# A fused attention and gated-recurrence kernel: a first load held back, and the instruction order of four engines redone

**Profile.** One profiled execution on the slowest core, in us unless ns is written; L12 is line 12 of the kernel. 1 busy time (PEld: TensorE's weight loads), 2 busy tenths in 40 slices (PEclk: granted clock), 3 DMA queues, 4 the chain that ended last, 5 costly groups with the idle time before them and its releaser, 6 DMA issues.

```text
span 107.9 us, 1910 instructions
## 1 busy us (share of the span) xinstructions
PE 98.9 (92%) x636; PEld 87.0 (81%) x636; DVE 74.6 (69%) x194; ACT 50.1 (46%) x107; POOL 33.5 (31%) x60
## 2 busy tenths in 40 slices
PE   6957999999699999999999899999999999999940
PEld 7656879988798986888788689899988888899930
DVE  0144678799997849999808699886890301988980
ACT  5021982765228956524457692263250604542540
POOL 5000607729275084673404202230040310000440
PEclk9999999999999999999999999999999999999999
DMA  3999989820000000000000000000002000331055
GB/s 43 289 407 417 422 273 349 270 79 0 0 6 3 0 0 3 0 0 0 0 6 0 0 0 0 0 9 0 0 0 97 0 0 6 113 130 49 0 194 194
DMA packets 5001, 9.06 MB, mean 84 GB/s; under 512 B 384, under 2 KB 3328, under 8 KB 4864
## 3 DMA queue, kind: packets, MB, share of 16 engines
q1 hardware_dynamic: 4576, 7.64, 20.3%
q10 hardware_dynamic: 416, 1.31, 3.5%
HBM read 6.85 MB, written 2.10 MB: 83 GB/s over the span
## 4 chain that ended last, share of the span: by engine, by line
PE 73%; DVE 12%; DMA 7%; issue 2%; ACT 1%; POOL 1%; SPq 1%; DVEq 0%; POOLq 0%; ACTq 0%
PE p_ring L1026 30%; PE p_ring L1078 10%; PE p_ring L1105 9%; DMA XX<-xx 7%; PE p_ring L1087 5%; PE p_scores L951 4%; PE p_slab L1004 3%; DVE H L666 2%; PE p_probsT L969 1%; DVE X L759 1%; PE p_slab L994 1%; PE p_scores L1129 1%; PE p_slab L993 1%; PE p_slab L1129 1%; DVE st L600 1%
## 5 line engine op out<-in xcount | busy, mean ns | idle before, releaser
L447 ACT ACTIVATE gate<-p_ring,bias 128x512 f32<-128x512 f32 x24 | 16.3, 692 | 21.8 <-PE p_ring L1087 15.2
L1026 PE MATMUL p_ring<-HT_hi,W_hi 128*128 128x512 f32 (+1 forms) x56 | 16.0, 370 | 0.0
L1026 PE MATMUL p_ring<-HT_lo,W_hi 128*128 128x512 f32 (+1 forms) x56 | 15.8, 369 | 0.0
L1026 PE MATMUL p_ring<-HT_hi,W_lo 128*128 128x512 f32 (+1 forms) x56 | 15.4, 364 | 0.0
L1026 PEld LDWEIGHTS p_ring<-HT_hi,W_lo 128*128 128x128 f32 x56 | 9.8, 189 | 1.7
L1026 PEld LDWEIGHTS p_ring<-HT_lo,W_hi 128*128 128x128 f32 x56 | 9.6, 189 | 1.7 <-DVE HT_lo L672 0.4
L1026 PEld LDWEIGHTS p_ring<-HT_hi,W_hi 128*128 128x128 f32 x56 | 9.3, 189 | 1.3 <-issue 0.2
L335 POOL TENSOR_TENSOR U_lo<-U,U_hi 128x256 fp32r<-128x256 f32 x8 | 6.0, 771 | 12.0 <-ACT U_hi L471 7.4
L694 DVE SCALAR_TENSOR_TENSOR add<-gate 128x512 f32<-128x512 f32 x8 | 5.5, 685 | 5.9 <-ACT gate L447 5.9
L433 ACT CAST HT_hi<-p_slab 128x512 fp32r<-128x512 f32 x8 | 4.6, 596 | 7.5 <-PE p_slab L1004 7.5
L462 ACT ACTIVATE head<-head 128x512 f32<-128x512 f32 (+1 forms) x10 | 5.4, 545 | 5.0 <-DVE head L734 3.6
(11 more groups left out here) (146 smaller groups left out, 234.4 us busy)
## 6 DMA issues: line engine op xcount, KB each, us to landing
XX<-xx SPq DMA_DIRECT2D x1, 1024.0 KB, 11.3
X<-x SPq DMA_DIRECT2D x2, 512.0 KB, 8.9
XX<-xT SPq DMA_DIRECT2D x2, 512.0 KB, 4.9
U<-uT ACTq DMA_DIRECT2D x1, 768.0 KB, 9.2
W<-wT SPq DMA_DIRECT2D x1, 768.0 KB, 9.5
out<-XX SPq DMA_DIRECT2D x3, 256.0 KB, 2.2
out<-X SPq DMA_DIRECT2D x3, 256.0 KB, 2.2
XX<-xx ACTq DMA_DIRECT2D x1, 512.0 KB, 4.9
```

The source lines that it names most:

```text
L447: nc.scalar.activation(gate[:, q, oc], p_ring[n % RING][:], ACT.Tanh, bias=bias[:, c:c + 1], scale=1.0 if q == 2 else 0.5).then_inc(s_act, 1)
L1026: last = mm(bank[:, half(h)], w[:, k, q, oc * P:(oc + 1) * P], ht[:, STEPS * g + t, k, half(h)], start=(start and k == 0), stop=(stop and ...
```

**Timings so far.**

| what | value |
|---|---|
| time, median of 3 | 109.52 us (109.39 to 110.02) |
| the profiled execution: its time, its span | 109.62 us, 107.9 us |
| TensorE busy in the span | 98.9 us (92%) |
| VectorE, ScalarE, GpSimd busy | 74.6 us, 50.1 us, 33.5 us |
| chain that ended last, by engine | PE 73%, DVE 12%, DMA 7%, issue 2% |
| DMA 5.4 to 13.5 us after the start | 407 to 422 GB/s |
| ScalarE's first load (512 KB) issued at | 0.95 us, 4.9 us to land |
| first x tile on SyncE's queue (512 KB) issued at | 1.70 us, 7.9 us to land |
| second slab's x (1024 KB) issued at | 2.82 us, 11.3 us to land |

**Reference program.**

```python
def xattn(proj_p, proj_q, W, b):
    trans_q = einsum('bqh,oh->bqo', proj_q, W) + b
    att_norm = softmax(einsum('bph,bqh->bpq', proj_p, trans_q), axis=-1)
    att_vec = einsum('bpq,bqh->bph', att_norm, proj_q)
    return relu(einsum('bph,oh->bpo', att_vec, W) + b)

def ffn(x, wf, uf, bf, wi, ui, bi, wc, uc, bc, wo, uo, bo, in_c):
    c = broadcast(in_c, (1024, 256))
    for xt in x:                       # two steps
        ft = sigmoid(xt @ wf.T + c @ uf.T + bf)
        it = sigmoid(xt @ wi.T + c @ ui.T + bi)
        gt = tanh(xt @ wc.T + c @ uc.T + bc)
        c = ft * c + it * gt
    return tanh(einsum('tbi,oi->tbo', x, wo) + c @ uo.T + bo)

x = x + xattn(layernorm(x), ctx, W, b)
x = x + ffn(layernorm(x), ...)
```

**Patch.** ScalarE waits for its first exponential before it issues its two loads. The list of steps is rewritten on TensorE, VectorE, ScalarE and GpSimd. VectorE's normalise is split into three steps (reciprocal, normalise, normalise_again), and its layernorm is one tile at a time where it was two, so that they can be placed one by one. The sum b_c is taken before the statistics of x; W_c's products come before those of the raw weights; t_hi, t_lo and the mixed copy come later; the fills number 24 as before, and 36 warming products stand at the start in one piece where they were 26, 1, 8 and 1. The computation stays the same.

The cut diff shows all of the GpSimd order, the functions, and the other orders up to the middle of the kernel; in what is left out of it the same steps change places in the same way.

```diff
@@ -362,33 +362,33 @@
 
             deviation1(0, 0, 2)
             deviation1(0, 2, TILES)
-            u_lo(0, 0)
-            t_mixed()
+            w_lo(0, 0)
+            w_lo(0, 1)
+            w_lo(0, 2)
             deviation1(1)
             deviation2(0, 0)
             deviation2(0, 1)
-            w_lo(0, 0)
-            w_lo(0, 1)
-            w_lo(0, 2)
             w_lo(1, 0)
             deviation1(2)
             w_lo(1, 1)
+            t_mixed()
+            u_lo(0, 0)
+            w_head_lo(0)
+            w_lo(1, 2)
+            w_head_lo(1)
             deviation2(1, 0)
+            u_head_lo(0)
             deviation2(1, 1)
+            deviation1(3)
             u_lo(1, 0)
             u_lo(0, 1)
-            w_lo(1, 2)
             u_lo(1, 1)
             u_lo(0, 2)
-            w_head_lo(0)
             u_lo(1, 2)
             deviation2(2, 0)
-            w_head_lo(1)
             deviation2(2, 1)
-            deviation1(3)
-            u_head_lo(0)
+            deviation2(3, 0)
             u_head_lo(1)
-            deviation2(3, 0)
             deviation2(3, 1)
             output(0, 0)
             output(0, 2)
@@ -400,6 +400,7 @@
 
             act.wait_ge(s_warm, 1)
             nc.scalar.activation(warm[:], warm[:], ACT.Exp).then_inc(s_warm, 1)
+            act.wait_ge(s_warm, 2)
             act.dma_start(XX[:, 0, 1], xx[:, 0, 1]).then_inc(l_x[0, 1], 16)
             act.dma_start(U[:, :, 0:GATES], uT[:, :, 0:GATES]).then_inc(l_u, 16)
 
@@ -508,49 +509,49 @@
                 act.wait_ge(l_uo, 16)
                 nc.scalar.copy(U_hi[:, :, HEAD], U[:, :, HEAD]).then_inc(s_head_hi, 1)
 
+            tc_copy(1)
             t_copy(1)
             t_copy(0)
-            tc_copy(1)
+            exponentials(0, 0)
             t_rows_copy()
-            t_hi()
-            exponentials(0, 0)
             exponentials(0, 1)
             probs_T_copy(0, 0, 2)
-            u_hi(0)
+            w_hi(0)
+            w_hi(1)
             probs_T_copy(0, 2, TILES)
-            w_hi(0)
+            t_hi()
             exponentials(1, 0)
             exponentials(1, 1)
             h_hi(0, 0)
-            w_hi(1)
+            h_hi(0, 1)
+            u_hi(0)
             probs_T_copy(1)
             probs_hi_again(1)
-            h_hi(0, 1)
+            w_head_hi()
+            exponentials(2, 0)
+            exponentials(2, 1)
             gate_tanh(0, 0, 0)
             gate_tanh(0, 0, 1)
-            exponentials(2, 0)
+            u_hi(1)
+            u_head_hi()
             gate_tanh(0, 0, 2)
-            exponentials(2, 1)
             gate_tanh(0, 0, 3)
+            probs_T_copy(2)
             h_hi(1, 0)
             h_hi(1, 1)
-            u_hi(1)
             gate_tanh(0, 0, 4)
-            probs_T_copy(2)
             gate_tanh(0, 0, 5)
             probs_hi_again(2)
             c_hi(0, 0, 0)
-            w_head_hi()
             c_hi(0, 0, 1)
             gate_tanh(0, 1, 0)
             gate_tanh(0, 1, 1)
+            gate_tanh(0, 1, 2)
             h_hi(2, 0)
-            gate_tanh(0, 1, 2)
             h_hi(2, 1)
             exponentials(3, 0)
+            exponentials(3, 1)
             gate_tanh(0, 1, 3)
-            exponentials(3, 1)
-            u_head_hi()
             gate_tanh(0, 1, 4)
             gate_tanh(0, 1, 5)
...
@@ -615,19 +616,26 @@
                 nc.vector.scalar_tensor_tensor(exp_bias[:, s, a:b], row_max[:, s, a:b], -1.0, rstd1[:, s, a:b],
                                                ALU.mult, ALU.mult).then_inc(s_ebias, b - a)
 
-            def normalise(s, a=0, b=TILES):
+            def reciprocal(s, a=0, b=TILES):
 
                 dve.wait_ge(s_exp, TILES * s + b)
                 nc.vector.reciprocal(row_rec[:, s, a:b], row_sum[:, s, a:b]).then_inc(s_rec, b - a)
+
+            def normalise(s, a=0, b=TILES):
+
                 dve.wait_ge(s_rec, TILES * s + b)
                 if s >= 2:
                     dve.wait_ge(s_pT, TILES * (s - 1))
-                rec = row_rec[:, s, a:b].unsqueeze(2)
-                nc.vector.tensor_tensor(probs_n[:, s % 2, a:b, 0:KEYS], probs[:, s, a:b], rec.to_broadcast([P, b - a, KEYS]),
-                                        ALU.mult).then_inc(s_pn, b - a)
-                if s > 0:
-                    nc.vector.tensor_tensor(probs_n[:, s % 2, :, KEYS:], probs[:, s, :, REST:],
-                                            rec.to_broadcast([P, TILES, AGAIN]), ALU.mult).then_inc(s_pn2, 1)
+                rec = row_rec[:, s, a:b].unsqueeze(2).to_broadcast([P, b - a, KEYS])
+                nc.vector.tensor_tensor(probs_n[:, s % 2, a:b, 0:KEYS], probs[:, s, a:b], rec, ALU.mult).then_inc(s_pn, b - a)
+
+            def normalise_again(s):
+
+                dve.wait_ge(s_rec, TILES * (s + 1))
+                if s >= 2:
+                    dve.wait_ge(s_pT, TILES * (s - 1))
+                rec = row_rec[:, s].unsqueeze(2).to_broadcast([P, TILES, AGAIN])
+                nc.vector.tensor_tensor(probs_n[:, s % 2, :, KEYS:], probs[:, s, :, REST:], rec, ALU.mult).then_inc(s_pn2, 1)
...
@@ -657,14 +665,13 @@
                     dve.wait_ge(s_st2, TILES * s + j + 1)
                     nc.vector.bn_aggr(mv2[:, s, j], st2[:, s, j]).then_inc(s_mv2, 1)
 
-            def layernorm(s, h):
+            def layernorm(s, j):
 
                 if s >= 2:
                     dve.wait_ge(s_hT, upto(s - 2, 1))
-                dve.wait_ge(s_rstd2, TILES * s + 2 * h + 2)
-                for j in (2 * h, 2 * h + 1):
-                    nc.vector.tensor_scalar(H[:, s % 2, j], x_row(s, j), mv2[:, s, j, 0:1], rstd2[:, s, j:j + 1],
-                                            ALU.subtract, ALU.mult).then_inc(s_h, 1)
+                dve.wait_ge(s_rstd2, TILES * s + 2 * (j // 2) + 2)
+                nc.vector.tensor_scalar(H[:, s % 2, j], x_row(s, j), mv2[:, s, j, 0:1], rstd2[:, s, j:j + 1],
+                                        ALU.subtract, ALU.mult).then_inc(s_h, 1)
 
...
@@ -811,119 +818,135 @@
             w_sums(1)
             w_means()
             w_centered(0)
+            bias_centered()
             w_centered(1)
-            bias_later()
+            tc_copy(0)
             stats1(0, 0)
-            bias_centered()
-            tc_copy(0)
             stats1(0, 1)
             score_max(0, 0, 2)
             max_scaled(0, 0, 2)
             score_max(0, 2, TILES)
-            t_lo()
             max_scaled(0, 2, TILES)
+            reciprocal(0, 0, 2)
             normalise(0, 0, 2)
+            reciprocal(0, 2, TILES)
             normalise(0, 2, TILES)
+            bias_later()
+            residual(0, 0)
             stats1(1, 0)
             stats1(1, 1)
-            residual(0, 0)
+            stats2(0, 0)
             score_max(1)
-            stats2(0, 0)
+            residual(0, 1)
             max_scaled(1)
-            residual(0, 1)
+            stats2(0, 1)
             layernorm(0, 0)
-            stats2(0, 1)
+            layernorm(0, 1)
+            stats1(2, 0)
+            bias_first()
+            reciprocal(1)
+            layernorm(0, 2)
+            stats1(2, 1)
+            layernorm(0, 3)
+            h_lo(0, 0)
+            normalise_again(1)
             normalise(1)
-            h_lo(0, 0)
-            bias_first()
-            stats1(2, 0)
-            layernorm(0, 1)
+            score_max(2)
+            h_lo(0, 1)
+            stats1(3, 0)
+            max_scaled(2)
             probs_lo(1)
-            stats1(2, 1)
-            h_lo(0, 1)
+            t_lo()
+            stats1(3, 1)
             residual(1, 0)
-            score_max(2)
             stats2(1, 0)
+            reciprocal(2)
             residual(1, 1)
+            normalise(2)
             stats2(1, 1)
-            max_scaled(2)
             layernorm(1, 0)
+            normalise_again(2)
             layernorm(1, 1)
             state_keep(0, 0, 0)
-            normalise(2)
+            layernorm(1, 2)
+            layernorm(1, 3)
             state_add(0, 0, 0)
+            probs_lo(2)
+            h_lo(1, 0)
             state_sum(0, 0, 0)
-            h_lo(1, 0)
-            probs_lo(2)
-            score_max(3)
+            state_add(0, 0, 1)
             h_lo(1, 1)
             state_keep(0, 0, 1)
-            state_add(0, 0, 1)
+            residual(2, 0)
             state_sum(0, 0, 1)
             c_lo(0, 0, 0)
-            residual(2, 0)
             stats2(2, 0)
-            c_lo(0, 0, 1)
             residual(2, 1)
             stats2(2, 1)
+            c_lo(0, 0, 1)
+            score_max(3)
             layernorm(2, 0)
-            stats1(3, 0)
+            max_scaled(3)
...
@@ -1189,102 +1212,98 @@
                         last = nc.tensor.transpose(p_rows[:, t * D + oc * P:t * D + (oc + 1) * P], T_T[:, oc, t], ident[:])
                 last.then_inc(s_trows, 1)
 
-            keep_warm(26, p_ring[0])
+            keep_warm(36, p_ring[0])
+            bias_mean()
+            tc_transposed(0)
```

(214 more changed lines are left out.)

**Estimate beforehand.** The prediction took TensorE as the limit from 27.8 us, so gains come mainly from reaching that stretch earlier. Its terms, 2.0 + 0.9 - 0.4 = 2.5 us saved, gave 107.0 us, range 105.6 to 108.7.

**Effect.** New time over old: 0.9749, so faster.

| | before | after |
|---|---|---|
| time, median (ratio 0.9749, 95% interval 0.9708 to 0.9789) | 109.77 us | 107.31 us |
| span of the profiled execution | 107.9 us | 105.3 us |
| TensorE's first turn of H starts | 22.59 us | 21.74 us |
| TensorE idle from there to its last matmul | 1.32 us | 0.00 us |
| its last matmul ends | 103.59 us | 100.90 us |

One of the four runs after took 109.91 us at a lower mean granted clock (0.984); the median counts it, while the ratio is that of the fast runs and does not, so the ratio is 2.5% where the two medians differ by 2.2%.

What follows compares the result with a forecast made beforehand.

Steps and rivals of the forecast that it cites:

- The step from TensorE's unbroken stretch: From 27.8 us TensorE is busy 32.03 of 32.20 us; the kernel gets shorter mainly by reaching that earlier.
- The start: Before the first layernorm (21.71 us): first x tile 1.5 to 2 us earlier, first scores near 8 us; 2.0 us gained.
- the second slab's x: Tile issued at 2.8 us takes 11.3 us to land; its scores can't start before about 14 us, losing part again.
- The late idle time: Second layernorm pair, slow beside GpSimd's subtractions, idles TensorE 0.92 us until 27.80; placed apart and earlier, 0.9 us gained.
- New waits: In the reordered instruction stream, which had almost none before: may cost 0.4 us.

**Why the prediction came true, and which of its steps did not.**

**The outcome.** 107.31 us was measured where 107.0 was forecast in a range of 105.6 to 108.7: 2.5% less than before by the ratio (0.9749, 0.9708 to 0.9789). The main cause is the order of the instructions: without the hold and with nothing put in its place it gave 1.5% (108.31 us, ratio 0.9848, 0.9807 to 0.9889), and 2.6% once TensorE's wait at the start was filled. With all the new orders, without the hold, and with TensorE's wait at the start filled with products of constants, the kernel took 107.10 us, ratio 0.9738 (0.9696 to 0.9779). Closing the two late idle times of TensorE within the old orders gave 1.1 us of it (ratio 0.9896, 0.9853 to 0.9939). The rest, some 1.7 us by the two ratios, goes with the rest of the new orders and the filled start; its single moves were not tried one by one, so how it is shared out among them is not shown. In the kernel as changed, the place of the filling is taken by the hold, which brings the last 1 us.

**The step from TensorE's unbroken stretch held.** The prediction took the sum at the start of the stretch in which TensorE is never idle. From the first turn of H to the last matmul both kernels issue 484 matmuls; before, they took 81.00 us with 79.68 busy, after, 79.16 us without idle time. The tail was the same to 0.1 us.

**The start: mechanism half right, size wrong.** The prediction gave 2.0 us at the first layernorm, from an earlier first tile; 0.82 us were measured (21.71 to 20.89). The tile did come earlier, but by 1.14 us (9.58 to 8.44) and not by 1.5 to 2, and the first scores started at 8.46 us. The prediction then named the second slab's x as what takes part of it back. That tile landed at 14.8 us and TensorE never waited for it; its scores started at 16.41 us, behind the first attention. By the chain of waits it was another load: U, queued behind the held one, took 11.2 us to land, and TensorE stood before U's first product until 14.04 us, with the first attention behind it. Without the hold, and with TensorE kept at full pace, the first scores started 1.27 us later and the first attention only 0.22 us later. With the attention put ahead of U's first product it started at 13.76 us instead of 14.66; that the first layernorm moves with it is likely (two of four runs took 105.79 and 106.33 us) but not shown.

**The late idle time: right.** The prediction took 0.9 us for the 0.92 us before the second turn of H. It is gone. What the prediction left out is that a second one, 0.39 us at 59.8 us, goes as well. Both stood behind VectorE instructions that ran beside GpSimd's subtractions: the layernorm pair took 1.32 us instead of 0.73, and two multiplications took 0.96 and 0.90 us. With the subtractions out of their way those two took 0.48 and 0.37 us, and the 0.39 us were gone. The layernorm needed only its place: moved forward in the old order it still ran beside the subtractions, 1.48 us for the pair, and the turn of H behind it started 1.2 us earlier without an idle time. The Trainium skill, page "SBUF — State Buffer", section "SBUF: two separate sides", says that VectorE and GpSimd share a pair of ports that one of them holds for a whole instruction. The traces agree for these forms, each tile of H taking 0.38 us alone and about 0.66 beside the subtractions.

**The layernorm's place alone would not have done it.** Moved forward in the old order, together with the rounding of U's head, it left an idle time of 0.88 us two products later, and the kernel gained 0.6 us. Only with VectorE's subtraction that this next product needs, and the one behind it, moved forward too did it gain 1.1.

**New waits: none.** The prediction allowed 0.4 us for them; from the first turn on TensorE has no idle time. These 0.4 us, the forgotten 0.39 and 0.52 us fewer of busy time for the same matmuls (some 0.3 of it at the same two waits, where the product ahead takes 1.08 and 0.55 us more than its kind from start to start and not 0.92 and 0.39; the cause of the rest is open) make up for the 1.2 us missing at the start: in the profiled spans 0.85 + 1.32 + 0.52 - 0.09 = 2.6 us against the forecast 2.5. The total was right partly because two errors met.

**What the hold does.** The prediction saw in it only an earlier tile. Without it, but with the new orders, the kernel took 108.31 us (ratio 0.9848, 0.9807 to 0.9889), 1 us more. It is not the tile that is missing then. The second part of the weights lands later, and TensorE idles 1.79 us at 5.7 us. It ran at half pace before that idle time, and it goes on at half pace behind it: products start every 0.51 us instead of every 0.26, until about 13 us. With the hold there is no idle time there, and the full pace comes at about 5.7 us. With 28 products of constants in that idle time and no hold the whole 1 us is back (107.10 us). So the filling of the idle time is shown to be worth 1 us; that it works by the pace is read from one profiled execution of each kernel, and the one without the hold took 109.36 us, more than most.

**What to carry to other kernels.**

Where the bottleneck engine runs without a break for most of the time, count only when that stretch begins and the idle time inside it; an idle time inside it is closed for good only when the next thing that the same queue owes is on time too. A transfer that is brought forward pushes another one back: find the first instruction that reads the one pushed back, and put the work that doesn't need it ahead. An idle time of TensorE near the start, while it still runs at half pace, can put off the full pace; try a filling before a change of the loads.

**What the runs showed of the hardware that was not expected.**

- In the kernel with the new orders and no hold TensorE worked without a break from 0.82 to 5.70 us at half pace, idled for 1.79 us, and stayed at half pace until about 13 us (0.51 against 0.26 us from start to start for the same products). The granted clock of all this read 1.00; only the rate of the rows shows it. The Trainium skill, page "TensorE: Matmul & The Clock Gate", section "What's actually happening", has TensorE at half rate when it has been idle and at full rate when it has been busy, which the factor of two agrees with; its section "Seeing it yourself" warns that the clock's trace records are not always reliable, which this stretch agrees with.
- The moment at which the full pace comes is not fixed by the program. Two kernels that differ only in late instructions ran the same two products of 128x154 at about 4 us, one in 0.53 us, the other in 0.88; both then idled 1.4 us, and both ran the next such pair in 0.53 us. So an idle time at half pace does not always put off the full one.
- After an idle time of 2.54 us (the old orders with the hold alone, the execution of 117.43 us) the granted clock was 0.50, the lower level of 1.2 GHz, for 14 us, although TensorE was busy all through them. This differs from what the Trainium skill has for a busy TensorE in the section named above, and the measurement decides. Runs of that kernel lay between 108.69 and 117.43 us. With the attention ahead of U's first product the clock was 0.50 from 16 to 18 us in one execution, with no idle time over 0.6 us since its first product.
- VectorE's statistics took 0.74 us for two tiles both beside GpSimd's subtractions (at 25.39 us in the kernel before) and away from them (0.75 us at 9.58), while the layernorm went up from 0.73 to 1.32 us and the two normalising multiplications from 0.48 to 0.96 and from 0.37 to 0.90 us beside them.
